# Local attention layers: another order of copies, norms, outputs and exponentials on ScalarE, of sums on VectorE, and of one gate product on TensorE

### What is the reference?

```python
def _layer(x, wqkv, qs, ksc, wo, lg, lb, w1, b1, w2, b2):   # x (4, 1024, 128)
    qkv = shift_token(x) @ wqkv                # 8 heads of 64
    q, k, v = ...
    q, k = l2norm(q) * qs, l2norm(k) * ksc
    q, k = rotary_xpos(q, k)
    o = local_attention(q, k, v)               # windows of 64, each sees itself and the one before
    x = x + o @ wo
    h = shift_token(x)
    h = (h - h.mean(-1)) / sqrt(h.var(-1) + 1e-5) * lg + lb
    a, g = split(h @ w1 + b1, 2)               # 341 columns each
    return x + (a * gelu(g)) @ w2 + b2

x = x + 0.5 * local(layernorm(x))
x = x + global_attention(layernorm(x))
return x + 0.5 * local(layernorm(x))
```

### What does the change do?

On ScalarE, in slot 0 the copies of q and k go ahead of the inverse norms, and the second gelu ahead of the copies of the turned probabilities; in slot 1 the copies of q and k go ahead of the copy of the outputs; in slot 3 the deviation goes ahead of the exponentials. On VectorE, the sum of the exponentials and its reciprocal are two calls, and in slots 0 and 1 the sum goes ahead of the sums of squares. On TensorE, the second gate product goes ahead of the scores. The work itself, the buffers and the waits of each call are the same.

```diff
@@ TensorE, step
                     if s == 0:
                         gate(0)
+                        gate(1)
                     if s == 1:
                         linear(0)
                     if s == 2:
...
                     scores(s)
-                    if s == 0:
-                        gate(1)
                     if s == 1:
                         linear(1)
                     turn_probs(s)
@@ VectorE, step
-                def sum_reciprocals(s):
+                def sum_exponentials(s):
                     tile, b = item(cur, s, 2)
                     if tile is None:
                         return
                     need(dve, exp_done, *tile, b + 1)
                     dve.tensor_reduce(psum_e[:, b % 2, 0, :], pr[:, b % 2, :, :], axis=AX, op=ALU.add).then_inc(esum_done.sem, 1)
+
+                def reciprocals(s):
+
+                    tile, b = item(cur, s, 2)
+                    if tile is None:
+                        return
                     need(dve, esum_done, *tile, b + 1)
                     need(dve, p_norm, *tile, 2 * (b - 1))
                     dve.reciprocal(psum_e[:, b % 2, 1, :], psum_e[:, b % 2, 0, :]).then_inc(rsum_done.sem, 1)
...
+                    if s < 2:
+                        sum_exponentials(s)
                     if tile0 is not None:
                         squares(s)
-                    sum_reciprocals(s)
+                    if s >= 2:
+                        sum_exponentials(s)
+                    reciprocals(s)
                     if tile0 is not None:
                         normalise(s)
@@ ScalarE, step
                     squares(s)
                     if s != 1:
                         keep_values(s)
-                    keep_outputs(s)
+                        keep_outputs(s)
+                    if s < 2:
+                        keep_qk(s)
                     if s == 1:
-                        keep_qk(s)
+                        keep_outputs(s)
                     inverse_norms(s)
-                    if s != 1:
+                    if s >= 2:
                         keep_qk(s)
                     if s == 0:
                         gelu(0)
+                        gelu(1)
                     if s == 3:
                         square_centred()
                     keep_probs(s)
                     if s == 0:
-                        gelu(1)
                         gelu(2)
                         act.preload_act_table_set("natural_log_exp_and_others")
-                    exponentials(s)
                     if s == 3:
                         deviation()
+                    exponentials(s)
```

### What does the profiler show before the change?

The page is one execution under the profiler, slowest core; times in us unless marked ns, Lnnn a source line. Parts: engine busy times, 40 slices in busy tenths (PEclk is TensorE's granted clock), DMA queues, the critical chain, the costliest instruction groups (busy, mean ns, idle before and its releaser), DMA issues. The chain is left out here.

```text
span 2435.5 us, 47172 instructions
## 1 busy us (share of the span) xinstructions
PE 2105.3 (86%) x16800; PEld 1087.2 (45%) x16800; DVE 1677.2 (69%) x1943; ACT 1471.3 (60%) x3182; POOL 986.5 (41%) x861
## 2 busy tenths in 40 slices
PE   4799999999999774999999999768999999999986
PEld 2455555555555332333433433224555555555553
DVE  3777777788777465666666666147777778787882
ACT  4567766766776431366656656436766676677663
POOL 0666666666666121000000000007666566566660
PEclk9899999999999886699999999769999999999997
DMA  3011111111111113011001100011111111111111
GB/s 95 20 23 26 22 22 38 31 32 22 22 22 22 35 42 102 21 40 40 29 34 41 37 27 20 1 30 27 23 22 22 22 40 29 32 22 22 22 25 39
DMA packets 55879, 75.48 MB, mean 31 GB/s; under 512 B 8904, under 2 KB 28188, under 8 KB 55744
## 3 DMA queue, kind: packets, MB, share of 16 engines
q1 hardware_dynamic: 55744, 73.68, 11.6%
HBM read 30.79 MB, written 8.39 MB: 16 GB/s over the span
## 5 line engine op out<-in xcount | busy, mean ns | idle before, releaser
L1185 DVE TENSOR_REDUCE nm<-psr 128x1 f32<-128x640 f32 (+6 forms) x352 | 354.0, 1028 | 169.0 <-PE psr L838 167.4
L1500 POOL TENSOR_TENSOR pr<-pr,psum_e 128x512 f32<-128x512 f32 x256 | 261.6, 1043 | 434.7 <-DVE psum_e L983 434.7
L1513 POOL TENSOR_TENSOR t<-qkn,rope_n 128x512 f32<-128x512 f32 x256 | 392.2, 1553 | 82.1 <-DVE qkn L1005 82.1
L1344 ACT ACTIVATE prT<-psr 128x512 f32<-128x512 f32 x256 | 142.8, 596 | 262.9 <-PE psr L691 261.8
L1356 ACT ACTIVATE pr<-ps,nmax 128x128 f32<-128x128 f32 x1024 | 278.6, 390 | 5.2 <-DVE nmax L1033 4.8
L646 PE MATMUL ps<-wqkv_s,hs 128*128 128x512 f32 x512 | 248.0, 608 | 26.1 <-DVE hs L970 9.1
L1519 POOL TENSOR_TENSOR t<-t 128x512 f32<-128x512 f32 x128 | 221.1, 1727 | 92.8 <-DVE t L1015 84.9
L1427 ACT ACTIVATE y_in<-ps 128x512 f32<-128x512 f32 x320 | 182.4, 596 | 123.6 <-PE ps L861 101.4
L1427 ACT ACTIVATE t<-ps 128x512 f32<-128x512 f32 (+2 forms) x304 | 152.7, 529 | 136.5 <-PE ps L861 103.8
L1033 DVE TENSOR_REDUCE nmax<-ps 128x8 f32<-128x1024 f32 x128 | 156.1, 1219 | 94.7 <-PE ps L677 94.7
L1537 POOL COPY gel<-y_att 128x256 f32<-128x256 f32 x16 | 6.4, 402 | 529.8 <-PE ps L874 529.8
(11 more groups left out here) (152 smaller groups left out, 4296.4 us busy)
## 6 DMA issues: line engine op xcount, KB each, us to landing
vprev<-vown SPq DMA_DIRECT2D x260, 128.0 KB, 2.3
prT<-scratch SPq DMA_DIRECT2D x24, 144.0 KB
pr<-scratch SPq DMA_DIRECT2D x72, 48.0 KB
wqkv_s<-wqkv SPq DMA_DIRECT2D x4, 768.0 KB, 4.5
scratch<-qT SPq DMA_DIRECT2D x24, 128.0 KB, 2.3
scratch<-oT SPq DMA_DIRECT2D x24, 128.0 KB, 2.3
qkn<-scratch SPq DMA_DIRECT2D x20, 144.0 KB
vown<-scratch SPq DMA_DIRECT2D x60, 48.0 KB
```

The source lines that it names most:

```text
L1185: dve.tensor_reduce(nm[:, g % 2, heads[0]:heads[0] + len(heads), t], where[:, :, 0:(t + 1) * P] if 2 <= t < 4 else flat, axis=AX, op=ALU.m ...
L1500: pool.tensor_tensor(half, half, psum_e[:, b % 2, 1, 4 * h:4 * h + 4].unsqueeze(2).broadcast_to([P, 4, P]), ALU.mult).then_inc(p_norm.sem, 1)
L1513: pool.tensor_tensor(dst, src, tab, ALU.mult).then_inc(t2_done.sem, 1)
```

### How fast was the old version?

| | |
|---|---|
| median of 3 runs | 2439.52 us (2437.33 to 2440.29) |
| the profiled execution: its time, its span | 2437.66 us, 2435.5 us |
| TensorE busy | 2105.3 us (86%) |
| VectorE busy | 1677.2 us (69%) |
| ScalarE busy | 1471.3 us (60%) |
| GpSimd busy | 986.5 us (41%) |
| granted clock of TensorE, mean | 0.947 |

### What did the forecast say?

TensorE was taken to bound the local layers, its longest gaps being waits for ScalarE's copy of k (80.5 us); 34.5 x (1.33 + 0.7) us = 70 us less gave 2370 us, 2345 to 2412 us in 8 of 10 cases.

### Did it help?

New time over old: 0.9717, so faster.

The changed kernel takes 2369.91 us (median of 4 runs, 2368.8 to 2371.54), the kernel before 2439.32 us in the same comparison: ratio 0.9717, 95% interval 0.9703 to 0.9732, which is 69.4 us less. The profiled execution took 2370.19 us.

A forecast was written before the change was run, and what follows sets the result against it.

The forecast's parts named there:

- 34.5 steps: Local layers: 69 waits of TensorE for k, about two a step, counted as 34.5 pairs, each giving 1.33 + 0.7 us.
- The copies fit ahead of ScalarE's wait for the sum of squares: Slot 0, ScalarE: the copies go into its 1.07 us wait before the norms, so k comes roughly 1.5 us sooner.
- the norms would start as late as before: Slot 0, ScalarE: with the copies of q and k put into the hole, the norms start no later than before.
- all of the 1.33 us back: Slot 0, TensorE: the whole wait of the second mask matmul for k's copy, 1.33 us, is given back.
- the sum ahead brings the probabilities in time there: Slot 0, VectorE: exponentials summed ahead of the squares should have the probabilities normalised in time for TensorE's transposes.
- about 0.7 us: Slot 1, TensorE: of the 1.19 us wait for k, about 0.7 us back; copies pass the output copy, ScalarE arrives sooner.
- the probabilities as the next wait in slot 0: Slot 0, TensorE: its transposes would wait next for the normalised probabilities, unless the sum of exponentials goes ahead.
- The second gate product was to fill what wait for k would be left: Slot 0, TensorE: the second gate product, a pair of matmuls in 1.13 us, fills any wait left for k.
- The layer norm's input was to come 1.9 us sooner by the early deviation: Slot 3, ScalarE: deviation ahead of the exponentials brings the layer norm's input about 1.9 us sooner; exponentials end about 1.5 us later.

### Why was the prediction right in its sum and wrong in three of its terms?

The forecast was 2370 us; measured were 2369.91 us. The forecast gain was 1.33 us in slot 0 and 0.7 us in slot 1, 2.03 us a step, over 34.5 steps; the typical step gave 2.09 us (46.87 to 44.78). The two terms were off in opposite directions by nearly the same amount, and the count of steps was too high, so the close hit is partly luck.

**The main cause.** In slots 0 and 1 two waits of TensorE stand one behind the other, for ScalarE's copy of k ahead of the scores and for the normalised probabilities behind them; before, the first hid most of the second. Copying q and k ahead of the norms in slot 0 and of the output in slot 1 takes away the first in slot 0 (1.35 us) and halves it in slot 1 (1.14 to 0.59 us); summing the exponentials ahead of the squares takes away the second in slot 1. With these two orders alone, and all else as before, a step takes 44.76 us, the same as with the whole change, and the kernel 2378.7 us, against 2435.6 us of the kernel before beside it. Neither has that effect by itself: with the copies alone a step took 46.12 us and the kernel 2411.2 us (2443.4 us before, beside it); with the sums alone the kernel took 2493.6 us, slower than the 2435.6 us of the kernel before, as the wait for k in slot 0 grew to 2.47 us and TensorE's granted clock fell behind it.

**Where it was right.** The copies fit ahead of ScalarE's wait for the sum of squares: k's copy ends 6.5 us into slot 0 instead of 8.3, and TensorE's waits for k fell from 80.5 to 25.4 us. The path through slots 2 and 3 is TensorE's own: they stayed at 22.7 us. That the norms would start as late as before did not hold: with the sum of squares behind the other sum they start 7.86 us into slot 0 instead of 6.73. With the whole change but the sum ahead in slot 1 alone they start at 6.73 again, and the step is no shorter.

**Slot 0: "all of the 1.33 us back" was too much.** The slot lost 0.91 us (12.36 to 11.45). The wait for k went entirely; about 0.4 us of it came back as the wait for the normalised probabilities, 0.27 us before their second half and a gap of about 0.1 us before the first. The step that failed is that the sum ahead brings the probabilities in time there: in slot 0 both sums run back to back behind the layer norm, so their order moves the reciprocal by only 0.2 us (7.95 to 7.74 us into the slot). With the sum ahead in slot 1 alone and the rest of the change in place, slot 0 was 0.23 us longer, slot 1 0.20 us shorter, and the kernel took 2369.3 us, as with both.

**Slot 1: "about 0.7 us" was too little.** k's wait there fell by 0.55 us (1.14 to 0.59), near the forecast, but the slot lost 1.15 us. The term left out what stands behind the scores: the prediction named the probabilities as the next wait in slot 0, not in slot 1. With the copies alone slot 1 stayed at 11.72 us, most of its gain turned into a new wait of 0.45 us for the probabilities; with the sum ahead as well it took 10.61 us. VectorE in slot 1 before:

```profile
580.33 1.22 DVE L996 TENSOR_REDUCE ss<-sqk 128x16 f32<-128x1024 f32 x1 [2.00 <-ACT sqk L1313]
...
582.79 0.20 DVE L983 RECIPROCAL psum_e<-psum_e 128x8 f32<-128x8 f32 x1
```

And after:

```profile
606.29 0.19 DVE L988 RECIPROCAL psum_e<-psum_e 128x8 f32<-128x8 f32 x1
```

Before, VectorE stood idle for 2.00 us until ScalarE had squared q and k; the sum ahead runs in that hole, and the reciprocal starts 6.87 us into the slot instead of 8.03, 1.16 us sooner.

**The count: 34.5 steps were too many.** Of the 69 waits for k before, 30 stand in slot 0 (39.4 us) and 32 in slot 1 (35.3 us). The other 7 (5.7 us) stand in slots 2 and 3, and the change left them as they were. At the forecast prices 30 and 32 waits would have given 62 us; the slots gave 31.3 and 34.3 us.

**Two parts that were credited and gave nothing in the step.** The second gate product was to fill what wait for k would be left: with it back behind the scores the kernel took 2370.6 us and a step 44.76 us. The layer norm's input was to come 1.9 us sooner by the early deviation. It did, but the layer norm's output did not: its first product started only 0.6 us sooner, behind an addition of VectorE that had waited 1.17 us for GpSimd, took 1.77 us instead of 1.20 beside an addition of GpSimd, and ended at the same point. The early deviation also took away a wait of 0.24 us that TensorE had for it at the start of slot 0; that came back in the wait for the layer norm's output, 0.47 us before and 0.78 us after. With the deviation put back, a step took 44.76 us again; the kernel took 2375.5 us, and where outside the typical step the 5.6 us come from is open. The Trainium skill, page "SBUF — State Buffer", section "Who interferes with whom", says that a VectorE instruction with two inputs in SBUF contends with a GpSimd instruction that reads SBUF, that the ports the two share are an exclusive lock, and that the order of issue decides who blocks. The rows agree: the product ended 0.55 us after the addition, whether it started 0.6 us sooner or not.

**A small term that was not in the sum.** In the profiled execution before, three steps of the second pass took 48.4 us instead of 46.9. One of them:

```profile
1801.80:1850.20 48.40, 44.70 (x383) 25.29 (x382) 36.79 (x41) 32.31 (x77) 28.95 (x27) 0.96 0.10 22
```

TensorE in this step, timeline:

```profile
1810.14 0.61 PE L672 MATMUL ps<-mask,identb 128*128 x1 [1.35 <-ACT kT L1334]
1810.68 1.99 PE L677 MATMUL ps<-kT,qT 64*64 64x128 f32 x32
```

The granted clock fell right behind the wait for k, and the scores' products took 1.99 us instead of 1.10. The three cost about 3 x 1.55 = 4.7 us of the 69; after the change no typical step has one.

### What carries over to other kernels?

In a pipeline of fixed orders, follow the bounding engine past the wait that you remove to the next wait on its list, and price that one too: here the first removal alone gave 0.75 us a step and both together 2.1. An order that is good behind one change can be a loss without it, as the sum ahead was here without the early copies, so parts of a reordering are judged together as well as one by one. Before crediting an earlier input, look at whether its consumer can end sooner, or only start sooner.

### What did the runs show of the hardware that was not expected?

- The granted clock fell behind short waits of TensorE. With the sums ahead and the copies as before, k's wait in slot 0 was 2.47 us, the granted clock behind it was 0.76 in the mean of the 7 us read there, and one pair of 128x512 products took 2.07 us instead of 1.13, as at the lower of the two levels (1.2 GHz). In the kernel before, with that wait at 1.35 us, most steps showed no fall and three did.
- A VectorE product beside GpSimd's addition took 1.77 us when it started 0.56 us behind the addition's start, and 1.20 us when it started 1.14 us behind it; both ended 0.55 us after the addition.
- A VectorE reciprocal right behind the sum that it depends on started 0.13 us after that sum's end; with the sum of squares between the two it started 0.08 us before that one's recorded end, and 0.2 us sooner in the slot.
